# Steps of a cross-attention loop in another order: probabilities turned ahead of attention rows, projection ahead of the weighted sum, residual rows ahead of the division

## The chip, the cores and the metric

The kernel runs on one core of a Trainium2 chip. The metric is the device time of one execution in microseconds (us). Work is divided by hand among the core's engines: TensorE multiplies matrices (the profile calls its matmuls PE and its weight loads PEld), VectorE (DVE), ScalarE (ACT) and GpSimd (POOL) compute on elements, SyncE (SP) issues transfers. Each engine works through its own list of instructions in order; semaphores hold it where it needs another engine's result.

## The reference

Input x has 32 sequences of 64 rows with 256 columns. Three blocks follow each other, each with a residual; the change lies in the first.

```python
x = x + xattn(layernorm(x), ctx)      # 16 heads of 16, causal, keys and values from ctx (64 wide)
x = x + attn(layernorm(x))            # 16 heads of 128, 4 key heads, cosine factors
x = x + ffn(layernorm(x))             # rounded activations and weights

def xattn(q, latent, Wq, Wkv, Wout):
    qh, kh, vh = heads(q @ Wq.T), *heads(split(latent @ Wkv.T))
    scores = where(causal, qh @ kh.T / 4, min)
    return merge(softmax(scores) @ vh) @ Wout.T
```

## The kernel before

The 2048 rows are 16 tiles of 128 (two sequences each), in four chunks of four tiles. `phase_1(c, more)` is written once for each of TensorE, VectorE and ScalarE, and treats cross attention as a pipeline over steps j = 0 to 3 of chunk c. Step (c, j) stands for tile n = 4c + j. In one step TensorE does:

- the causal mask and the scores of tile n (L1420, L1427), once VectorE has moved the scores before them out of PSUM (`p1_sh`);
- `transpose_o` of tile n-2: two matmuls that turn its attention rows `on_sb` (L396), after `normalise_o` on VectorE (`p1_on`);
- `transpose_probs` of tile n-1: eight matmuls that turn its probabilities `sc_sb` (L396), after the exponential on ScalarE (`p1_p`);
- a "front" for the chunk ahead: values of this chunk at j = 0 (L1301), keys at j = 1 (L1290), normalised rows turned at j = 2, queries projected at j = 3. In the last chunk it prepares the second attention block: rows at j = 1, keys at j = 2 and 3;
- `attend` of tile n-1: the weighted sum of the values, 32 small matmuls with the turned probabilities `pT_sb` (L1337);
- `project` of tile n-2: six matmuls of the turned attention rows, as a high and a low half `xoT_hi` and `xoT_lo`, with the output weights (L1271 to L1273 with `xwout_hi`).

Each of these results leaves PSUM through another engine. ScalarE copies the turned probabilities (`evacuate_probs`, L662), casts the turned attention rows to their high half (`evacuate_oT`, L666), takes the exponential (L675) and evacuates the fronts (`h_front` and the like). VectorE takes the maximum of the scores (L947), subtracts the high half from the attention rows for their low half (`oT_low`, L909; it appears as `wo_lo<-psum,xoT_hi`, whose space it borrows), shifts the scores by their maximum (L951), divides the weighted sum by its last column (`normalise_o`, L901 and L903) and adds the projection to the residual rows (`add_cross`, L915). At j = 0 it also makes row statistics (L863 to L878), at j = 1 normalised rows (L883), at j = 2 the low half of those rows turned (L893).

The order in which an engine does all this is the order of the code; nothing else schedules it. Behind the loop stand the last turns, weighted sum and projections, mixed with the first queries of the second block; that stretch's code is not touched.

Of the kernel before, what the change touches and what calls it, by code (L numbers as in the profile page):

```python
# [42 lines left out]
CT = 4  # L43
# [34 lines left out]
def build(nc, x, ctxT, x_wqT, x_wkT, x_wvT, x_woutT, a_wq, a_wk, a_wv, a_wo, f_norm, f_wgvT, f_woutT,  # L78
          c_ident, c_causal, c_cosq, c_cosk, out):
    es = ExitStack()  # L80
    with es:
# [237 lines left out]
        def has(c, o):  # L319


            return not isinstance(c, int) or 0 <= c * CT + o < TILES
# [287 lines left out]
        def _(act):  # L610
# [37 lines left out]
            def h_front(c):  # L648
                act.wait_ge(p1_hT, c + 1)
                nc.scalar.copy(hT_hi[:, :, :], bank(2, 2)).then_inc(p1_hi, 1)  # L650

            def h_front_2(c, banks=0):
                act.wait_ge(p2_hT, c + 1)
                nc.scalar.copy(hT_hi[:, :, :], bank(banks, 2)).then_inc(p2_hi, 1)
# [5 lines left out]
            def evacuate_probs(c, o):  # L660
                act.wait_ge(p1_pT, c * CT + o + 1)
                nc.scalar.copy(pT_sb[:, o % 2, :], bank(4, 2)).then_inc(p1_pe, 1)  # L662
# [4 lines left out]

            def phase_1(c, more):
                for j in range(CT):
                    if has(c, j - 2):  # L670
                        evacuate_oT(c, j - 2)
                    if has(c, j - 1):
                        evacuate_probs(c, j - 1)
                    act.wait_ge(p1_sh, c * CT + j + 1)
                    nc.scalar.activation(sc_sb[:, j % 2, :], sc_sb[:, j % 2, :],  # L675
                                         ACT.Exp).then_inc(p1_p, 1)
                    if j == 1 and more:
                        k_front(c + 1)
                    if j == 2 and more:
                        h_front(c + 1)  # L680
                    if j == 1 and not more:
                        h_front_2(0, banks=2)
                    if j == 3 and more:
                        q_front(c + 1)
                    if j == 0 and has(c, -1):
                        v_front(c)
# [165 lines left out]
        def _(dve):  # L852
# [12 lines left out]
            def joined_stats(use, first, n):  # L865
                dve.wait_ge(s_stat, n * 2 * CT + CT)
                nc.vector.memset(carrier[:, 0:1], 0.0)
                for j in range(CT):
                    nc.vector.bn_aggr(mv_c[:, j, :], bn[:, j, :]).then_inc(s_stat, 1)
                dve.wait_ge(s_stat, (n + 1) * 2 * CT)  # L870
                nc.vector.tensor_scalar(veps[:, use, bass.ds(first, CT)], mv_c[:, :, 1],
                                        1.0, EPS, ALU.mult, ALU.add)
                if use == 2:


                    nc.vector.tensor_scalar(veps[:, 3, bass.ds(first, CT)], mv_c[:, :, 1],
                                            1.0 + EPS, EPS * EPS, ALU.mult, ALU.add)
                nc.vector.tensor_scalar(mv[:, bass.ds(first, CT), :], mv_c[:, :, :],  # L878
                                        1.0, None, ALU.mult).then_inc(s_mv, 1)
# [17 lines left out]
            def normalise_o(c, o):  # L897
                n, i = c * CT + o, o % 2
                pv = psum[:, 6, 0:XH * XV].rearrange("p (h v) -> p h v", h=XH)
                dve.wait_ge(p1_o, n + 1)  # L900
                nc.vector.reciprocal(small[:, 2 + i, :], pv[:, :, XD]).then_inc(p1_rc, 1)  # L901
                dve.wait_ge(p1_rc, n + 1)
                nc.vector.tensor_tensor(on_sb[:, i, :].rearrange("p (h v) -> p h v", h=XH),  # L903
                                        pv[:, :, 0:XD], per_head(small[:, 2 + i, :], XD),
                                        ALU.mult).then_inc(p1_on, 1)
# [33 lines left out]
            def phase_1(c, more):  # L939

                first = not has(c, -1)
                for j in range(CT):
                    n, i = c * CT + j, j % 2
                    s = sc_sb[:, i, :].rearrange("p (h k) -> p h k", h=XH)
                    ps = bank(0, 2).rearrange("p (h k) -> p h k", h=XH)
                    dve.wait_ge(p1_s, n + 1)
                    nc.vector.tensor_reduce(small[:, i, :], ps, AX.X, ALU.max).then_inc(p1_mx, 1)  # L947
                    if has(c, j - 2):
                        oT_low(c, j - 2)
                    dve.wait_ge(p1_mx, n + 1)  # L950
                    nc.vector.tensor_tensor(s, ps, per_head(small[:, i, :], SQ),  # L951
                                            ALU.subtract).then_inc(p1_sh, 1)
                    if j == 0 and more:
                        dve.wait_ge(s_x[c + 1], 16)
                        nc.vector.memset(carrier[:, 4 + c:5 + c], 0.0)
                        tile_stats(c * CT + CT)
                    if has(c, j - 1):
                        normalise_o(c, j - 1)
                    if has(c, j - 2):
                        add_cross(c, j - 2)  # L960
                    if j == 0 and more:
                        joined_stats(0, c * CT + CT, 1 if first else 2 * c)
                    if j == 1 and more:
                        dve.wait_ge(s_rstd, 2 if first else 2 * c + 1)
                        normalise(0, c + 1, p1_hn)
                    if j == 2 and more:
                        low_half(p1_hi, p1_lo, 2, c + 1)
                    if j == 0 and not more:
                        dve.wait_ge(s_rstd, CHUNKS)
                        normalise(1, 0, p2_hn)  # L970
                    if j == 1 and not more:
                        low_half(p2_hi, p2_lo, 2, 0)
                    if j >= 2 and not more:
                        evacuate_k(0, j - 2, banks=2)
                    if j == 3 and c == 1:
                        new_rows_stats(0, 3)

# [290 lines left out]
        def _(pe):  # L1268
# [132 lines left out]
            def phase_1(c, more):  # L1401

                for j in range(CT):
# [29 lines left out]
                    if c == 0 and j == 0:  # L1433
                        pe.wait_ge(s_wv, 16 * 2 * KD)
                        v_front(0, banks=2)
                    if has(c, j - 2):
                        transpose_o(c, j - 2)
                    if has(c, j - 1):
                        transpose_probs(c, j - 1)
                    if j == 0 and has(c, -1):  # L1440
                        v_front(c)
                    if j == 1 and more:
# [11 lines left out]
                    if j >= 2 and not more:  # L1454
                        if j == 2:
                            pe.wait_ge(s_pieceused, N_Q_K_V)
                        k_front_2(0, j - 2, banks=2)
                    if has(c, j - 1):
                        attend(c, j - 1)
                    if has(c, j - 2):  # L1460
                        project(c, j - 2)

            spare = on_sb[:, 0, :].bitcast(BF16)
            pe.wait_ge(s_spare, 1)
# [303 lines left out]
```

## Time and profile before

| | |
|---|---|
| median of 3 timed runs | 486.57 us (486.06 to 486.67) |
| the profiled execution | 484.87 us, of which its span 483.1 us |
| TensorE matmuls busy | 467.9 us (97%) |
| VectorE, ScalarE, GpSimd busy | 391.7, 209.6, 200.4 us |
| the touched loop | about 18 to 108 us of the span |

The profile shows one execution. Its busy time of matmuls counts modelled ends, so that TensorE can be busy on paper and still wait. Of a wait the profile names what ended it.

### The profile page before, as it was taken

The numbers are of one execution on the slowest core, as the hardware profiler recorded it, in microseconds if no ns is written. First come the engines' busy times: TensorE is split into PE (matmuls) and PEld (weight loads), VectorE is DVE, ScalarE is ACT, GpSimd is POOL, SyncE is SP. The second block draws the span as 40 slices with busy tenths as digits, with TensorE's granted clock in tenths as the row PEclk, the third lists the DMA queues.
The fourth block names the chain that finished last, engine by engine and source line by source line (L and its number), as shares of the span: only waits on it lengthen the run. The fifth ranks groups of instructions, "written<-read, shape, count | busy, mean of one in ns | idle before, by whom it ended". The sixth has DMA issues, their size and how long they took to land.

```text
span 483.1 us, 11158 instructions
## 1 busy us (share of the span) xinstructions
PE 467.9 (97%) x4672; PEld 383.7 (79%) x4672; DVE 391.7 (81%) x808; ACT 209.6 (43%) x316; POOL 200.4 (41%) x192
## 2 busy tenths in 40 slices
PE   8799999999999999999999999999999999998995
PEld 3577767777788888888888888888888888875564
DVE  5778797775888887878987678899686898799995
ACT  4666556642562331232222333234133222658885
POOL 4343435052000399999540400042400014527896
PEclk9999999999999999999999999999999999999999
DMA  4734343420430011112000000000000000000112
GB/s 120 200 59 141 69 105 74 130 89 1 132 110 1 1 45 43 45 45 56 1 2 2 1 1 0 1 1 2 1 1 1 1 1 1 1 1 23 40 39 78
DMA packets 21346, 20.15 MB, mean 42 GB/s; under 512 B 9136, under 2 KB 17200, under 8 KB 21296
## 3 DMA queue, kind: packets, MB, share of 16 engines
q1 hardware_dynamic: 20832, 18.98, 14.0%
q8 instruction: 37, 0.61, 0.5%
q10 hardware_dynamic: 464, 0.46, 0.3%
q14 instruction: 13, 0.11, 0.1%
HBM read 15.76 MB, written 2.10 MB: 37 GB/s over the span
## 4 chain that ended last, share of the span: by engine, by line
PE 86%; POOL 3%; issue 3%; DVE 3%; ACT 2%; DMA 1%; ACTq 0%; POOLq 0%; DVEq 0%
PE psum L1271 11%; PE psum L1273 10%; PE psum L1272 10%; PE psum L1533 8%; PE psum L396 7%; PE psum L1638 7%; PE psum L1535 6%; PE psum L1537 6%; PE psum L1520 6%; PE psum L1337 3%; PE psum L1558 3%; PE psum L1427 2%; PE psum L1603 2%; ACT pT_sb L662 1%; PE psum L393 1%
## 5 line engine op out<-in xcount | busy, mean ns | idle before, releaser
L1533 PE MATMUL psum<-wo_hi,oT_hi 128*128 128x256 f32 x256 | 77.6, 303 | 0.0
L727 ACT CAST oT_hi<-psum 128x512 fp32r<-128x512 f32 x64 | 34.4, 589 | 95.3 <-PE psum L1520 95.3
L1537 PE MATMUL psum<-wo_hi,oT_lo 128*128 128x256 f32 x256 | 72.0, 281 | 0.0
L1535 PE MATMUL psum<-wo_lo,oT_hi 128*128 128x256 f32 x256 | 72.0, 281 | 0.0
L490 POOL TENSOR_TENSOR rstd<-veps,power 128x4 f32<-128x4 f32 (+1 forms) x11 | 13.8, 1255 | 101.1 <-DVE mv L878 93.6
L831 ACT CAST pT_hi<-psum 128x512 fp32r<-128x512 f32 x32 | 18.8, 587 | 79.3 <-PE psum L396 79.3
L1533 PEld LDWEIGHTS psum<-wo_hi,oT_hi 128*128 128x128 f32 x256 | 48.1, 188 | 4.6
L1271 PE MATMUL psum<-hT_hi,wq_hi 128*128 128x512 f32 x128 | 50.9, 398 | 0.3 <-DVE kT L929 0.3
L1272 PE MATMUL psum<-hT_hi,wq_lo 128*128 128x512 f32 x128 | 50.1, 391 | 0.0
L1273 PE MATMUL psum<-hT_lo,wq_hi 128*128 128x512 f32 x128 | 50.1, 391 | 0.0
L935 DVE TENSOR_TENSOR qT_sb<-psum,cosq 128x512 f32<-128x512 f32 x64 | 43.7, 683 | 7.3 <-PE psum L1273 7.1
L1535 PEld LDWEIGHTS psum<-wo_lo,oT_hi 128*128 128x128 f32 x256 | 48.5, 189 | 0.6
L1537 PEld LDWEIGHTS psum<-wo_hi,oT_lo 128*128 128x128 f32 x256 | 48.1, 188 | 0.0
L1037 DVE TENSOR_TENSOR oT_lo<-psum,oT_hi 128x512 fp32r<-128x512 f32 x64 | 43.4, 682 | 2.4 <-ACT oT_hi L727 1.0
L1638 PE MATMUL psum<-kT,qT_sb 128*64 128x64 f32 x1024 | 36.9, 225 | 0.6 <-DVE qT_sb L935 0.6
L568 POOL TENSOR_TENSOR sc_sb<-sc_sb,norm_w 128x256 f32<-128x256 f32 x16 | 12.2, 771 | 60.5 <-DVE sc_sb L1084 60.5
L1638 PEld LDWEIGHTS psum<-kT,qT_sb 128*64 128x64 f32 x1024 | 32.4, 138 | 5.4 <-issue 1.2
L396 PE MATMUL psum<-ident,sc_sb 128*128 128x128 f32 x256 | 35.8, 273 | 0.5 <-ACT sc_sb L675 0.3
L396 PEld LDWEIGHTS psum<-ident,sc_sb 128*128 128x128 f32 x256 | 30.1, 140 | 5.6 <-DVE sc_sb L1189 0.8
L1170 DVE TENSOR_REDUCE small<-psum 128x8 f32<-128x512 f32 x32 | 22.0, 687 | 14.0 <-PE psum L1638 13.9
L1558 PE MATMUL psum<-wgv,uT_sb 128*128 128x512 bf16 x128 | 31.4, 380 | 0.3 <-DVE hid L1107 0.3
L544 POOL TENSOR_SCALAR stage<-stage,winv 128x512 f32<-128x512 f32 x12 | 24.2, 2013 | 12.5 <-DVE winv L1063 12.5
(166 smaller groups left out, 1166.1 us busy)
## 6 DMA issues: line engine op xcount, KB each, us to landing
stage<-a_wq SPq DMA_DIRECT2D x8, 256.0 KB, 3.1
stage<-a_wo SPq DMA_DIRECT2D x8, 256.0 KB, 2.7
wgv<-f_wgvT SPq DMA_DIRECT2D x4, 512.0 KB, 3.8
stage<-f_wgvT SPq DMA_DIRECT2D x8, 256.0 KB, 2.6
out<-xres SPq DMA_DIRECT2D x16, 128.0 KB, 1.7
xres<-x SPq DMA_DIRECT2D x3, 512.0 KB, 4.9
kbd<-kraw SPq DMA_DIRECT2D x48, 32.0 KB, 2.1
wdown<-f_woutT SPq DMA_DIRECT2D x4, 256.0 KB, 4.2
```

The costliest lines, as they stand in the source:

```text
L396: return nc.tensor.matmul(dst, src, idn, start=True, stop=True, is_transpose=True)
L727: nc.scalar.copy(o_rows(oT_hi, s, e), bank(4 + e).rearrange("p (t h q) -> p t h q", t=2, h=GH)).then_inc(p2_oh, 1)
L935: nc.vector.tensor_tensor(qT2[:, h % 2, :, :], bank(h % 2).rearrange("p (b k) -> p b k", b=CB), per_batch(cosq), ALU.mult).then_inc(p2_qe, 1)
L1037: nc.vector.tensor_tensor(o_rows(oT_lo, s, e), bank(4 + e).rearrange("p (t h q) -> p t h q", t=2, h=GH), f32(o_rows(oT_hi, s, e)), ALU.sub ...
L1271: nc.tensor.matmul(dst, w_hi, m_hi, start=k == 0, stop=False)
L1272: nc.tensor.matmul(dst, w_lo, m_hi, start=False, stop=False)
L1273: return nc.tensor.matmul(dst, w_hi, m_lo, start=False, stop=k == nk - 1)
L1533: nc.tensor.matmul(y, oT_hi[:, s, h, cs], wo_hi[:, a, :], start=a == 0 and t % 2 == 0, stop=False, skip_group_check=True)
L1535: nc.tensor.matmul(y, oT_hi[:, s, h, cs], wo_lo[:, a, :], start=False, stop=False, skip_group_check=True)
L1537: last = nc.tensor.matmul(y, oT_lo[:, s, h, cs], wo_hi[:, a, :], start=False, stop=a == AH - 1, skip_group_check=True)
L1558: last = nc.tensor.matmul(bank(banks + h), uT_sb[:, t % SLOTS, k * P:(k + 1) * P], wgv[:, k, c0 + h * HALF:c0 + (h + 1) * HALF], start=k = ...
L1638: last = nc.tensor.matmul(psum[e * SQ:(e + 1) * SQ, 3, b * SQ:(b + 1) * SQ], qT2[:, e, b, :], kT[:, i // 2, b * SQ:(b + 1) * SQ], start=Tr ...
```

## The change

Four orders change, in three copies of `phase_1`; no instruction is added or left out. On ScalarE the copy of the turned probabilities goes ahead of the cast of the attention rows, and the cast of the turned normalised rows (`h_front`, `h_front_2`) ahead of the exponential. On VectorE the statistics and the residual rows go ahead of the division, which becomes the last work of a step but for the new rows' statistics. On TensorE the probabilities are turned ahead of the attention rows, and the projection stands ahead of the weighted sum. The pieces of the diff are in this order: ScalarE, VectorE (two), TensorE (two).

```diff
             def phase_1(c, more):
                 for j in range(CT):
+                    if has(c, j - 1):
+                        evacuate_probs(c, j - 1)
                     if has(c, j - 2):
                         evacuate_oT(c, j - 2)
-                    if has(c, j - 1):
-                        evacuate_probs(c, j - 1)
+                    if j == 2 and more:
+                        h_front(c + 1)
+                    if j == 1 and not more:
+                        h_front_2(0, banks=2)
                     act.wait_ge(p1_sh, c * CT + j + 1)
                     nc.scalar.activation(sc_sb[:, j % 2, :], sc_sb[:, j % 2, :],
                                          ACT.Exp).then_inc(p1_p, 1)
                     if j == 1 and more:
                         k_front(c + 1)
-                    if j == 2 and more:
-                        h_front(c + 1)
-                    if j == 1 and not more:
-                        h_front_2(0, banks=2)
...
                         tile_stats(c * CT + CT)
-                    if has(c, j - 1):
-                        normalise_o(c, j - 1)
+                    if j == 0 and more:
+                        joined_stats(0, c * CT + CT, 1 if first else 2 * c)
                     if has(c, j - 2):
                         add_cross(c, j - 2)
-                    if j == 0 and more:
-                        joined_stats(0, c * CT + CT, 1 if first else 2 * c)
...
+                    if has(c, j - 1):
+                        normalise_o(c, j - 1)
                     if j == 3 and c == 1:
                         new_rows_stats(0, 3)
...
+                    if has(c, j - 1):
+                        transpose_probs(c, j - 1)
                     if has(c, j - 2):
                         transpose_o(c, j - 2)
-                    if has(c, j - 1):
-                        transpose_probs(c, j - 1)
...
+                    if has(c, j - 2):
+                        project(c, j - 2)
                     if has(c, j - 1):
                         attend(c, j - 1)
-                    if has(c, j - 2):
-                        project(c, j - 2)
```

TensorE in step (0, 2), before; `on_sb` are attention rows, `sc_sb` probabilities, `hn` the next chunk's rows:

```order
 L1427 MATMUL psum<-kbd,qT_sb 64x256 x8
 L396 MATMUL psum<-ident,on_sb 128x128 x2
 L396 MATMUL psum<-ident,sc_sb 128x128 x8
 L396 MATMUL psum<-ident,hn 128x128 x8
 L1337 MATMUL psum<-vbd,pT_sb 64x34 x16
 L1271 MATMUL psum<-xwout_hi,xoT_hi 128x256
 L1272 MATMUL psum<-xwout_hi,wo_lo 128x256
 L1273 MATMUL psum<-wo_lo,xoT_hi 128x256
```

The same place in the changed kernel:

```order
 L1427 MATMUL psum<-kbd,qT_sb 64x256 x8
 L396 MATMUL psum<-ident,sc_sb 128x128 x8
 L396 MATMUL psum<-ident,on_sb 128x128 x2
 L396 MATMUL psum<-ident,hn 128x128 x8
 L1271 MATMUL psum<-xwout_hi,xoT_hi 128x256
 L1272 MATMUL psum<-xwout_hi,wo_lo 128x256
 L1273 MATMUL psum<-wo_lo,xoT_hi 128x256
```

The two turns change places, and the projection, of which three of the six matmuls are shown, has moved from behind the weighted sum (L1337) to ahead of it.

ScalarE over steps (0, 2) and (0, 3), before:

```order
 L666 CAST xoT_hi<-psum 128x256
 L662 COPY pT_sb<-psum 128x1024
 L675 ACTIVATE sc_sb<-sc_sb 128x1024
 L650 CAST hT_hi<-psum 128x1024
 L666 CAST xoT_hi<-psum 128x256
```

And in the changed kernel, where the exponential's line has become L679:

```order
 L662 COPY pT_sb<-psum 128x1024
 L666 CAST xoT_hi<-psum 128x256
 L650 CAST hT_hi<-psum 128x1024
 L679 ACTIVATE sc_sb<-sc_sb 128x1024
 L662 COPY pT_sb<-psum 128x1024
```

The cast of the attention rows stands behind the copy, and the cast of the turned rows ahead of the exponential.

VectorE in step (2, 0), where statistics are made, and at the start of (2, 1), as a piece of the difference:

```order
 L863 BN_STATS bn<-xres 128x6 x4
-L901 RECIPROCAL small<-psum 128x16
-L903 TENSOR_TENSOR on_sb<-psum,small 128x256
-L915 TENSOR_TENSOR xres<-xres,psum 128x256
-L867 MEMSET carrier 128x1
-L869 BN_AGGR mv_c<-bn 128x2 x4
-L871 TENSOR_SCALAR veps<-mv_c 128x4
-L878 TENSOR_SCALAR mv<-mv_c 128x8
-L947 TENSOR_REDUCE small<-psum 128x16
-L909 TENSOR_TENSOR wo_lo<-psum,xoT_hi 128x256
-L951 TENSOR_TENSOR sc_sb<-psum,small 128x1024
```

The division (L901, L903) stood ahead of the residual rows (L915) and the statistics (L867 to L878); in the changed kernel it stands behind both, directly ahead of the next maximum (L947).

## Rows read from the trace of the kernel before

**Rows 1.** The page: busy us (share of the span) of TensorE and the others.

```profile
PE 467.9 (97%) x4672; PEld 383.7 (79%) x4672; DVE 391.7 (81%) x808; ACT 209.6 (43%) x316; POOL 200.4 (41%) x192
```

**Rows 2.** Stretches (1, 0), (2, 0), (2, 1), (0, 3), (2, 3), (3, 2); columns in the header.

```profile
core 0: us, PE busy (x) PEld busy (x) DVE busy (x) ACT busy (x) POOL busy (x), PEclk, DMA share, GB/s
36.98:42.55 5.57, 5.50 (x101) 4.31 (x100) 4.61 (x11) 2.89 (x4) 0.00 (x0) 1.00 0.68 190
60.94:66.52 5.58, 5.51 (x102) 4.32 (x102) 5.40 (x19) 1.80 (x3) 1.01 (x1) 1.00 0.41 84
66.52:72.83 6.31, 5.57 (x73) 3.75 (x72) 5.90 (x18) 5.00 (x7) 4.15 (x5) 1.00 0.45 127
29.57:36.98 7.41, 7.41 (x82) 5.63 (x82) 4.92 (x7) 4.49 (x6) 2.42 (x3) 1.00 0.37 51
78.42:85.66 7.24, 7.24 (x82) 5.63 (x82) 4.92 (x7) 4.33 (x6) 2.33 (x3) 1.00 0.42 79
96.81:102.61 5.80, 5.80 (x75) 4.48 (x74) 4.92 (x7) 3.28 (x4) 4.84 (x6) 1.00 0.29 93
```

**Rows 3.** Timeline of step (2, 2): start, us, engine, line, [idle before, releaser].

```profile
72.83 0.11 PEld L1420 LDWEIGHTS psum<-causal_bf,ident_bf 64*64 64x64 bf16 x4
...
74.04 0.20 PEld L396 LDWEIGHTS psum<-ident,on_sb 128*128 128x128 f32 x2 [0.39 <-issue]
...
74.21 0.90 PEld L396 LDWEIGHTS psum<-ident,sc_sb 128*128 128x128 f32 x8
...
74.51 0.37 ACT L666 CAST xoT_hi<-psum 128x256 fp32r<-128x256 f32 x1 [0.72 <-PE psum L396]
74.72 1.22 DVE L947 TENSOR_REDUCE small<-psum 128x16 f32<-128x1024 f32 x1
...
75.19 1.04 PE L396 MATMUL psum<-ident,hn 128*128 128x128 f32 x8
75.39 1.01 ACT L662 COPY pT_sb<-psum 128x1024 f32<-128x1024 f32 x1 [0.50 <-PE psum L396]
...
75.85 0.41 DVE L909 TENSOR_TENSOR wo_lo<-psum,xoT_hi 128x256 fp32r<-128x256 f32 x1
76.18 1.21 DVE L951 TENSOR_TENSOR sc_sb<-psum,small 128x1024 f32<-128x1024 f32 x1
76.45 1.01 PEld L1337 LDWEIGHTS psum<-vbd,pT_sb 128*64 128x64 f32 x32 [0.47 <-ACT pT_sb L662]
...
77.43 1.06 ACT L675 ACTIVATE sc_sb<-sc_sb 128x1024 f32<-128x1024 f32 x1 [1.03 <-DVE sc_sb L951]
77.51 0.19 PEld L1271 LDWEIGHTS psum<-xwout_hi,xoT_hi 128*128 128x128 f32 x1
...
77.63 0.26 DVE L901 RECIPROCAL small<-psum 128x16 f32<-128x16 f32 x1 [0.23 <-PE psum L1337]
...
78.39 1.00 ACT L650 CAST hT_hi<-psum 128x1024 fp32r<-128x1024 f32 x1
78.42 0.11 PEld L1420 LDWEIGHTS psum<-causal_bf,ident_bf 64*64 64x64 bf16 x4
```

**Rows 4.** Timeline behind the loop: ScalarE's copy and cast, VectorE's subtraction.

```profile
109.40 1.01 ACT L662 COPY pT_sb<-psum 128x1024 f32<-128x1024 f32 x1 [1.65 <-PE psum L396]
...
110.31 0.38 ACT L666 CAST xoT_hi<-psum 128x256 fp32r<-128x256 f32 x1
...
110.72 0.42 DVE L909 TENSOR_TENSOR wo_lo<-psum,xoT_hi 128x256 fp32r<-128x256 f32 x1 [1.17 <-ACT xoT_hi L666]
```

**Rows 5.** Timeline of step (0, 3): a TensorE load that waits for VectorE.

```profile
30.73 1.23 DVE L893 TENSOR_TENSOR hT_lo<-psum,hT_hi 128x1024 fp32r<-128x1024 f32 x1 [0.64 <-ACT hT_hi L650]
...
32.01 0.19 PEld L1271 LDWEIGHTS psum<-hT_hi,xwq_hi 128*128 128x128 f32 x1 [0.17 <-DVE hT_lo L893]
```

**Rows 6.** Timeline of step (2, 1): the first turn waits for the division.

```profile
68.45 0.20 PEld L396 LDWEIGHTS psum<-ident,on_sb 128*128 128x128 f32 x2 [1.12 <-DVE on_sb L903]
```

**Rows 7.** Timeline, last projection of step (3, 3) and the turns behind it.

```profile
107.51 0.19 PEld L1271 LDWEIGHTS psum<-xwout_hi,xoT_hi 128*128 128x128 f32 x1
...
108.22 0.90 PEld L396 LDWEIGHTS psum<-ident,sc_sb 128*128 128x128 f32 x8
```

## The prediction, made before the changed kernel ran

> **What bounds the kernel now.** I read first the page's busy times: TensorE is busy for 467.9 us, 97% of the span [rows 1], so whatever lengthens TensorE's own sequence lengthens the kernel. All edits lie in the loop of cross attention, so I then cut that loop into its steps, each from the first weight load of the causal mask to the next one [rows 2]. A step is called (c, j), chunk and tile. From (0, 2) to (3, 3) there are fourteen. Eight of them last 5.57 to 5.59 us ((1, 0) and (2, 0) stand for them, 5.57 and 5.58); the odd ones are (2, 1) with 6.31, the three with the query projection, of which the first and the last are shown, 7.41 and 7.24 (7.22 between them), (3, 2) with 5.80, and (3, 3), which has no next mask load and ends with the next turns, 102.61 to 108.22, 5.61 [rows 2, 7]. Third, the timeline of one ordinary step, (2, 2), gives the chain inside it [rows 3]. Times here are counted from the step's start at 72.83:
>
> - 1.21: the turns of the attention rows begin, 1.38: those of the probabilities. Then come the turns of the next chunk's rows, the "front" of this step, whose matmuls end at 76.23, that is 3.40.
> - 2.56: ScalarE starts to copy the turned probabilities, 1.18 after their first weight load; the copy takes 1.01.
> - 3.62: the weighted sum starts, 0.05 after the copy. So TensorE stands for 0.22. In steps whose front is that of keys or values, the front ends within 0.1 of this point.
> - 1.06 later the projection starts, 0.91 after that the next step. 3.62 + 1.06 + 0.91 = 5.59, the step.
>
> The small cast of the attention rows (0.37) is done at 2.05 already: ScalarE does it while the probabilities are still being turned, and VectorE's subtraction for the low half (0.41, at 3.02) is over long before the projection asks for it at 4.68. That cover is what the change touches.
>
> **The change part by part.** No instruction is added or dropped; all of it is order.
>
> *Probabilities ahead of attention rows, on TensorE and ScalarE.* The copy can begin at 1.21 + 1.18 = 2.39. But the cast now stands behind the copy in ScalarE's order. The kernel has this order once already, after the loop: copy at 109.40, cast at 110.31, subtraction at 110.72 [rows 4]. So copy to cast is 0.91, cast to subtraction 0.41. The subtraction takes 0.41, and a TensorE load that waits for VectorE starts 0.05 after its end (subtraction over at 31.96, load at 32.01) [rows 5]. The projection can therefore not start before 2.39 + 0.91 + 0.41 + 0.46 = 4.17.
>
> *Projection ahead of the weighted sum.* It is now the projection for which TensorE comes at about 3.4 to 3.6, and it waits until 4.17; before, the weighted sum waited until 3.62. The stall of 0.22 grows to about 0.77. What follows costs what it did: projection to a next instruction on half arrays 0.91, weighted sum to the next load 1.06 [rows 3]. New ordinary step: 4.17 + 0.91 + 1.06 = 6.14.
>
> Against this: eight steps x (6.14 - 5.58) = +4.48. Step (2, 1) now holds a stall of 1.12 in which all turns stand behind the late attention rows [rows 6]; in the new order the probabilities go first and the vector delay ends before the subtraction is due, so it too becomes 6.14: -0.17. Step (3, 2) has a longer front (its six matmuls on keys), which ends near 3.8, still before 4.17: 6.14 - 5.80 = +0.34.
>
> *The subtraction delays the softmax.* VectorE is in order, and the shift of the scores stands behind the subtraction. It starts 0.33 after it (76.18 against 75.85, [rows 3]), so at 3.71 + 0.33 = 4.04, ends at 5.25, and the exponential runs from 5.29 to 6.35. In an ordinary step the next turns of probabilities are due at 6.14 + 1.21 = 7.35: covered. After step (3, 3) no scores follow, the turns come at once, and they need the exponential: 6.35 + 0.05 = 6.40 instead of 5.61, +0.79. In the three steps with the query projection, that front is long enough to hide the cast, but ScalarE scales the queries behind the exponential. A copy of that size starts 0.96 after the exponential's start and takes 1.00 (77.43 and 78.39, [rows 3]): 5.29 + 0.96 + 1.00 + 0.05 = 7.30 to the next scores. Against 7.41, 7.22 and 7.24 that is +0.03 in all.
>
> *Division last on VectorE, residual rows and statistics ahead.* The weighted sum starts at 4.17 + 0.91 = 5.08. The reciprocal came 1.18 after it before (77.63 against 76.45), so 6.26 now, and the short division behind it follows at once. TensorE asks for it behind the next probabilities, after 7.35 + 0.87. It costs nothing, its cover is over 1 us; past that, each microsecond late would cost one. In the statistics steps (1, 0) and (2, 0) VectorE is busy 4.61 and 5.40 [rows 2] and gains an idle stretch of about 1.1 before the subtraction, so the next step's maximum starts up to 0.9 late. It takes 1.22 [rows 3] and would end by about 3.5, before 3.71, when the cast releases the subtraction. Taken as nothing; the other end is a rival below.
>
> *Rounded rows (h_front, h_front_2) ahead of the exponential.* Those turns end at 3.40, the cast at 3.67, the copy of 1.00 at 4.7, and the exponential is not due before 5.29. Nothing; without that cover up to 0.6 in each of four steps.
>
> SyncE's and GpSimd's orders stay; their waits for row sums and context move with the chunks, which grow from 24 to 25.7 us, so the spreading of keys has more time.
>
> Sum: 4.48 - 0.17 + 0.34 + 0.79 + 0.03 = +5.47 us. The profiled execution takes 484.87 us (span 483.1 and 1.77 around it), so 490.3 for one like it. The three timed runs have a median of 486.57, which is 1.70 more; on that footing **492.0 us**. Behind the loop TensorE is busy without a break that this could fill, so I let nothing be won back.
>
> One bound is open: how soon the weighted sum's loads may follow the projection. Behind the loop the next loads for the whole array stand 0.71 after the projection's first (107.51, 108.22) [rows 7]; those for half arrays stand 0.91 after it [rows 3], a gap of 0.20. The weighted sum loads half arrays too, so I take 0.91; the other end is 0.71. The Trainium skill, "TensorE: Matmul & The Clock Gate", section "Architectural detail: the array is 16× 32×32, not 1× 128×128", says that TensorE can pull weight loads ahead of matmuls in flight, while ScalarE and VectorE are strictly first in, first out. By that rule the gap could go (the sum would be 3.5, rival D), and ScalarE could not save the cast.
>
> **Rivals.** What a measurement of this kernel can tell from no change is about 0.2%, 1.0 us.
>
> A, faster. The probabilities are released 0.17 earlier and the wait ahead of the weighted sum goes. If the projection's operands were there when the front ends, four steps would save 0.22, the others up to 0.05, and (2, 1) its 0.73: about -1.9, 484.7. It decides when copy, cast and subtraction end by 3.4 instead of 4.17, so when the copy kept ScalarE for under 0.2 instead of 0.91. The copy and the cast behind the loop [rows 4] speak against it. Chance 0.04.
>
> B, no change: the projection's wait just takes the place of the other, the chain being 0.5 shorter than its rows make it [rows 4, 5]. 486.6, chance 0.05.
>
> C, slower still. VectorE becomes the bound in and behind the statistics steps: stalls like that of (2, 1), 0.73 over an ordinary step, in (1, 1), (2, 1) and one more. For it speaks that VectorE is busy 5.40 of 5.58 in (2, 0), against it that the late maximum hides behind copy and cast. +2.2 on top: 494.2, chance 0.12.
>
> D, the gap behind the projection vanishes: ten steps x 0.20 = 2.0 less, 490.0. Against it stands the mask load of 78.42. The Trainium skill's rule on loads pulled ahead (the page named above) speaks for it. Chance 0.08.
>
> The forecast itself, 490.8 to 493.3 for small misses of its five links: 0.71.
>
> **How the numbers follow.** The range holds the forecast and the most part of C and D: 489.8 to 494.3. Faster 0.04 (A), same 0.05 (B), slower 0.91 (the rest).
>
> **What would show it.** In the changed profile: copy at 2.4 of an ordinary step and cast 0.9 behind it; the projection's first load at 4.2, released by VectorE's subtraction; no wait ahead of the weighted sum; steps of 6.1; the query steps still near 7.3, with their end set by ScalarE; after (3, 3) turns that wait for the exponential; the stretch behind the loop as long as before. I am wrong if the cast runs before the copy is over, or if the maximum of (1, 1) or (2, 1) ends after the cast.

## The result, and the profile after

The changed kernel takes 490.8 us in the median of four runs (490.29 to 491.95), beside 486.62 for the kernel before on the same chip (486.06 to 486.83): a ratio of 1.0094, 95% interval 1.0076 to 1.0112. It is slower, by 3.7 to 5.5 us. The profiled execution took 490.29 us with a span of 488.5, which is 5.42 us more than before, and 5.4 in the span.

The page, busy us of each engine as in [rows 1]:

```profile
PE 467.7 (96%) x4663; PEld 383.8 (79%) x4672; DVE 392.0 (80%) x808; ACT 208.7 (43%) x316; POOL 200.4 (41%) x192
```

No engine works more or less than it did: TensorE 467.7 us against 467.9. All of the loss is TensorE standing. The stretches by step, cut as in [rows 2], stand in this order: (1, 0), (2, 0), (2, 1), (2, 2), (2, 3), (3, 2), and at last (3, 3), up to the turns behind it.

```profile
core 0: us, PE busy (x) PEld busy (x) DVE busy (x) ACT busy (x) POOL busy (x), PEclk, DMA share, GB/s
37.87:43.97 6.10, 5.51 (x101) 4.32 (x101) 4.22 (x9) 2.14 (x3) 0.00 (x0) 1.00 0.69 209
63.42:69.52 6.10, 5.51 (x100) 4.33 (x100) 5.99 (x21) 2.14 (x3) 1.89 (x3) 1.00 0.57 148
69.52:75.61 6.09, 5.58 (x76) 3.74 (x72) 5.53 (x18) 4.40 (x6) 3.84 (x4) 1.00 0.27 87
75.61:81.71 6.10, 5.36 (x81) 4.33 (x77) 4.99 (x10) 4.17 (x6) 4.20 (x5) 1.00 0.22 59
81.71:88.97 7.26, 7.08 (x84) 5.68 (x80) 4.53 (x8) 3.46 (x5) 1.45 (x2) 1.00 0.33 47
101.16:107.25 6.09, 5.87 (x78) 4.47 (x74) 4.86 (x8) 2.34 (x4) 3.77 (x4) 1.00 0.40 126
107.25:113.61 6.36, 5.95 (x79) 4.48 (x75) 4.64 (x9) 2.56 (x4) 0.00 (x0) 1.00 0.02 7
```

Ten of the fourteen steps are 6.09 to 6.10 long now, those that were 5.57 to 5.59 and the odd ones (2, 1) and (3, 2) too; the query steps take 7.26 or 7.27, the last one 6.36. Over the fourteen steps that is 89.10 us against 84.23, +4.87. The granted clock is 1.00 throughout. The timeline of step (2, 2), as in [rows 3]:

```profile
75.61 0.11 PEld L1420 LDWEIGHTS psum<-causal_bf,ident_bf 64*64 64x64 bf16 x4
...
76.58 0.42 DVE L903 TENSOR_TENSOR on_sb<-psum,small 128x256 f32<-128x256 f32 x1
76.82 0.86 PEld L396 LDWEIGHTS psum<-ident,sc_sb 128*128 128x128 f32 x8 [0.39 <-issue]
...
77.64 0.25 PEld L396 LDWEIGHTS psum<-ident,on_sb 128*128 128x128 f32 x2
77.95 1.01 ACT L662 COPY pT_sb<-psum 128x1024 f32<-128x1024 f32 x1 [1.23 <-PE psum L396]
77.97 1.04 PE L396 MATMUL psum<-ident,hn 128*128 128x128 f32 x8
78.87 0.37 ACT L666 CAST xoT_hi<-psum 128x256 fp32r<-128x256 f32 x1
79.12 1.03 ACT L650 CAST hT_hi<-psum 128x1024 fp32r<-128x1024 f32 x1
79.27 0.42 DVE L909 TENSOR_TENSOR wo_lo<-psum,xoT_hi 128x256 fp32r<-128x256 f32 x1 [1.08 <-ACT xoT_hi L666]
79.61 1.22 DVE L951 TENSOR_TENSOR sc_sb<-psum,small 128x1024 f32<-128x1024 f32 x1
79.75 0.19 PEld L1271 LDWEIGHTS psum<-xwout_hi,xoT_hi 128*128 128x128 f32 x1 [0.98 <-DVE wo_lo L909]
80.65 1.01 PEld L1337 LDWEIGHTS psum<-vbd,pT_sb 128*64 128x64 f32 x32
80.86 1.06 ACT L679 ACTIVATE sc_sb<-sc_sb 128x1024 f32<-128x1024 f32 x1 [0.70 <-DVE sc_sb L951]
81.71 0.11 PEld L1420 LDWEIGHTS psum<-causal_bf,ident_bf 64*64 64x64 bf16 x4
```

Counted from 75.61: copy at 2.34, cast at 3.26, subtraction at 3.66, projection at 4.14, weighted sum at 5.04, end at 6.10. TensorE's front matmuls end at 3.40, and its projection then waits for L909, which waits for the cast, which stands behind the copy. The weighted sum waits for nothing. The waits for that subtraction, 18 to 118 us (us in total, times, longest); the eleven are the steps without a query projection:

```profile
PEld psum L1271 <- DVE wo_lo L909: 9.8, 11, 1.3
PE psum L1271 <- DVE wo_lo L909: 5.6, 11, 0.7
```

### The profile page after: what moved, and what is told of

It is laid out like the page before. It is cut to its first block, busy times and chain, and to the rows that moved or that the text cites. A ratio compares the mean times of both kernels' runs of the same rounds, so it can differ in the third digit from the quotient of the medians.

```text
span 488.5 us, 11149 instructions
## 1 busy us (share of the span) xinstructions
PE 467.7 (96%) x4663; PEld 383.8 (79%) x4672; DVE 392.0 (80%) x808; ACT 208.7 (43%) x316; POOL 200.4 (41%) x192
## 4 chain that ended last, share of the span: by engine, by line
PE 82%; ACT 5%; DVE 4%; issue 3%; POOL 3%; DMA 1%; SPq 0%; ACTq 0%; POOLq 0%; DVEq 0%
PE psum L1271 11%; PE psum L1273 10%; PE psum L1272 10%; PE psum L1533 7%; PE psum L1638 7%; PE psum L396 7%; PE psum L1535 6%; PE psum L1537 6%; PE psum L1520 6%; PE psum L1558 3%; PE psum L1337 3%; ACT pT_sb L662 2%; PE psum L1427 2%; PE psum L1603 2%; DVE wo_lo L909 1%
## 5 line engine op out<-in xcount | busy, mean ns | idle before, releaser
L1558 PE MATMUL psum<-wgv,uT_sb 128*128 128x512 bf16 x119 | 30.0, 379 | 0.9 <-DVE hid L1107 0.3
L544 POOL TENSOR_SCALAR stage<-stage,winv 128x512 f32<-128x512 f32 x12 | 24.2, 2016 | 12.9 <-DVE winv L1063 12.9
```

Source lines behind the costliest of these rows:

```text
L1558: last = nc.tensor.matmul(bank(banks + h), uT_sb[:, t % SLOTS, k * P:(k + 1) * P], wgv[:, k, c0 + h * HALF:c0 + (h + 1) * HALF], start=k = ...
```

## The experiments

The reason put forward (theory T): the loss is ScalarE's order, since the small cast now waits out a copy that it does not need. The rival (R1): it is the projection ahead of the weighted sum, which costs whatever ScalarE does. A second one (R2): VectorE's division at the end is what stands late. All kernels compute the whole reference. Each ratio is to the kernel before on the same chip, with its 95% interval.

**1. The changed kernel with ScalarE's old order.**

```diff
+                    if has(c, j - 2):
+                        evacuate_oT(c, j - 2)
                     if has(c, j - 1):
                         evacuate_probs(c, j - 1)
-                    if has(c, j - 2):
-                        evacuate_oT(c, j - 2)
```

> The changed kernel with one thing undone: on ScalarE the cast of the attention rows stands ahead of the copy of the probabilities again; TensorE's and VectorE's new orders stay. Theory (the cast queued behind the copy is the whole cost): the cast starts at 2.5 of a step, the subtraction at about 2.9, the projection is no longer waited for and starts when the front ends, 3.4 to 3.6; ordinary steps take 5.4 to 5.6, the query steps 7.0, the stall of step (2, 1) is gone, and the time is 484 to 485.5 us, below both kernels. Rival (the new order of projection and weighted sum, or the late division, costs by itself): steps stay at 5.9 or more and the time at 489 or more.

485.69 us, 1.0003 (0.9988 to 1.0018): the whole loss is gone, but the gain on the kernel before that was expected did not come. Timeline of its step (2, 2):

```profile
74.12 0.11 PEld L1420 LDWEIGHTS psum<-causal_bf,ident_bf 64*64 64x64 bf16 x4
...
76.67 0.37 ACT L666 CAST xoT_hi<-psum 128x256 fp32r<-128x256 f32 x1 [1.45 <-PE psum L396]
76.94 1.02 ACT L662 COPY pT_sb<-psum 128x1024 f32<-128x1024 f32 x1
77.08 0.42 DVE L909 TENSOR_TENSOR wo_lo<-psum,xoT_hi 128x256 fp32r<-128x256 f32 x1
77.55 0.19 PEld L1271 LDWEIGHTS psum<-xwout_hi,xoT_hi 128*128 128x128 f32 x1 [0.28 <-DVE wo_lo L909]
78.46 1.01 PEld L1337 LDWEIGHTS psum<-vbd,pT_sb 128*64 128x64 f32 x32
```

The projection starts at 3.43 instead of 4.14, and this step takes 5.40, less than any before. T stands: with the new orders of TensorE and VectorE kept, nothing is lost. So inside the whole change neither R1 nor R2 costs by itself; alone, in the kernel before, each part does (experiment 3). But the sum of the fourteen steps is 84.43, no better than 84.23: what the ordinary steps win, step (1, 2) gives back with 7.07, (2, 0) with 6.33 and (2, 1) with 5.96. In (1, 2) the culprit is GpSimd, which splits weights ahead of the reciprocal root that the rows wait for:

```profile
47.05 1.27 POOL L500 TENSOR_TENSOR wq_lo<-stage,wq_hi 128x512 fp32r<-128x512 f32 x1
48.28 1.01 POOL L490 TENSOR_TENSOR rstd<-veps,power 128x4 f32<-128x4 f32 x1
49.33 1.38 DVE L883 TENSOR_SCALAR hn<-xres,mv,rstd 128x256 f32<-128x256 f32 x4 [2.10 <-POOL rstd L490]
...
51.39 0.20 PEld L396 LDWEIGHTS psum<-ident,on_sb 128*128 128x128 f32 x2 [1.58 <-DVE on_sb L903]
```

**2. The dose: the copy in two halves, the cast between them** (to the changed kernel). The helper `evacuate_probs` now copies the half it is given, waits ahead of the first and signals behind the second; behind the loop both halves are called in a row. The call in the loop:

```diff
...
                     if has(c, j - 1):
-                        evacuate_probs(c, j - 1)
+                        evacuate_probs(c, j - 1, 0)
                     if has(c, j - 2):
                         evacuate_oT(c, j - 2)
+                    if has(c, j - 1):
+                        evacuate_probs(c, j - 1, 1)
```

> The changed kernel with ScalarE's copy of the probabilities cut in two halves and the cast of the attention rows between them. Theory (each 0.1 us that the cast is late lengthens a step by 0.1): a half copy keeps the cast back 0.5 instead of 0.91, the projection starts at 3.7 instead of 4.13, ordinary steps take 5.7 instead of 6.10, query steps 7.0, the turns after (3, 3) come at 6.0. That is about 3.5 us below the changed kernel, so 0.1 to 0.4% above the kernel before. Rival (the price is not that of the cast's lateness, or halves have their own): less than 1.5 us below the changed kernel.

486.67 us, 1.0019 (1.001 to 1.0027). Its timeline, step (3, 3):

```profile
107.32 0.59 ACT L663 COPY pT_sb<-psum 128x512 f32<-128x512 f32 x1 [2.13 <-PE psum L396]
...
107.81 0.38 ACT L669 CAST xoT_hi<-psum 128x256 fp32r<-128x256 f32 x1
...
108.07 0.61 ACT L663 COPY pT_sb<-psum 128x512 f32<-128x512 f32 x1
...
108.22 0.42 DVE L915 TENSOR_TENSOR wo_lo<-psum,xoT_hi 128x256 fp32r<-128x256 f32 x1 [0.65 <-ACT xoT_hi L669]
```

The cast stands 0.49 behind the start of what is ahead of it, not 0.92, and ordinary steps fall from 6.10 to 5.67, by the same 0.43. The length of such a step follows the distance from copy to cast one for one. Not all steps do: (1, 2), (2, 0) and (2, 2) take 6.33, 6.33 and 6.55, as other waits for VectorE come to light there, as in experiment 1, and the fourteen sum to 85.89.

**3. Each part alone, to the kernel before.** Turns and copy ahead:

```diff
-                    if has(c, j - 2):
-                        evacuate_oT(c, j - 2)
                     if has(c, j - 1):
                         evacuate_probs(c, j - 1)
+                    if has(c, j - 2):
+                        evacuate_oT(c, j - 2)
...
-                    if has(c, j - 2):
-                        transpose_o(c, j - 2)
                     if has(c, j - 1):
                         transpose_probs(c, j - 1)
+                    if has(c, j - 2):
+                        transpose_o(c, j - 2)
```

> The kernel before with one part of the change alone: probabilities turned and copied ahead of the attention rows, on TensorE and ScalarE; the weighted sum still stands ahead of the projection. Theory: the projection comes at 4.5 and finds the low half (due at 4.1), so TensorE does not wait there; what is left is the softmax, 1.1 us later in every step, which costs 0.8 after step (3, 3) and makes VectorE late in and behind the statistics steps; step (2, 1) loses its stall. 486.5 to 490 us, 488 likeliest. Rival (the late low half costs TensorE wherever it stands): 490.8 us and waits ahead of the projection.

489.0 us, 1.0067 (1.0054 to 1.008). The steps with values as their front and those with the next rows take 5.44 and 5.36, less than before: with the weighted sum first, TensorE has work while the cast waits. The loss comes by the subtraction that holds up the softmax. The steps (1, 1), (2, 1) and (3, 1) take 5.90 to 5.92, the query steps rise to 8.1; its timeline in (2, 3):

```profile
81.66 1.22 DVE L893 TENSOR_TENSOR hT_lo<-psum,hT_hi 128x1024 fp32r<-128x1024 f32 x1 [1.08 <-ACT hT_hi L650]
...
82.93 0.19 PEld L1271 LDWEIGHTS psum<-hT_hi,xwq_hi 128*128 128x128 f32 x1 [0.86 <-DVE hT_lo L893]
```

The rounded rows stand behind a late exponential here. (3, 2) takes 6.77 and (3, 3) 6.35. So the total was about as expected, its place in part another.

Projection ahead of the weighted sum:

```diff
-                    if has(c, j - 1):
-                        attend(c, j - 1)
                     if has(c, j - 2):
                         project(c, j - 2)
+                    if has(c, j - 1):
+                        attend(c, j - 1)
```

> The kernel before with one part of the change alone: the projection ahead of the weighted sum on TensorE. Theory: the low half is there at 3.4 of a step, so the projection itself is never waited for; but the weighted sum ends 0.8 later than before and VectorE's residual rows, normalised rows and low half stand behind the division that needs it, so the next maximum comes late in two of four steps: gains of 0.15 in some steps, losses up to 0.4 in others, 485.5 to 487.5 us. Rival (the swap on TensorE is what costs): about the changed kernel's 490.8 us.

489.05 us, 1.0066 (1.0045 to 1.0087), 1.5 to 3.5 us more than expected. The waits of this kernel, 18 to 118 us:

```profile
PEld psum L396 <- DVE on_sb L903: 7.0, 15, 0.7
PEld psum L1271 <- DVE wo_lo L909: 6.9, 8, 1.3
```

The projection was to be waited for never; it was eight times, up to 1.3, since VectorE's subtraction came late. The weighted sum now ends a step, and the division, whose turns still come first in the next, is what they wait for in all fifteen. I had left that out, but in most of them it costs little: 0.46, where TensorE stands 0.39 anyway [rows 3]. The loss lies in a few steps, (2, 2) with 7.54, (2, 0) with 6.66 and (0, 2) with 6.27 above all; in (2, 2) VectorE also waited for GpSimd's root, 1.51. So R1 is not nothing by itself: with the other orders as they were, the projection ahead costs 3.2 us.

VectorE's part, the division last and the statistics and residual rows ahead of it:

```diff
-                    if has(c, j - 1):
-                        normalise_o(c, j - 1)
+                    if j == 0 and more:
+                        joined_stats(0, c * CT + CT, 1 if first else 2 * c)
                     if has(c, j - 2):
                         add_cross(c, j - 2)
-                    if j == 0 and more:
-                        joined_stats(0, c * CT + CT, 1 if first else 2 * c)
...
+                    if has(c, j - 1):
+                        normalise_o(c, j - 1)
```

> The kernel before with one part of the change alone: VectorE's statistics and residual rows ahead of the division. Theory: the residual rows wait for a projection that ends at 5.7 of a step, the division comes after them and after the front's rows, at 7.5 to 7.8, while TensorE turns attention rows first, at 6.8 (5.58 + 1.21): a stall of about 1 us in eight or nine steps, 493 to 496 us. Rival (the late division is harmless, as it was reckoned inside the whole change): 486.6 us.

503.69 us, 1.0365 (1.0336 to 1.0395), 8 to 11 more than expected. TensorE turns the attention rows first in this kernel, so every late division stops it: the fifteen waits for `on_sb` sum to 22.6 us. Stretches (2, 0) and (2, 1):

```profile
66.36:72.17 5.81, 5.59 (x101) 4.32 (x100) 5.59 (x20) 1.40 (x3) 1.82 (x3) 1.00 0.55 151
72.17:83.29 11.12, 8.34 (x72) 5.65 (x72) 6.57 (x17) 6.37 (x7) 3.95 (x4) 0.69 0.18 48
```

Step (2, 1) lasted 11.12 at a mean granted clock of 0.69, step (3, 1) 10.96 at 0.84. That part, a slower clock, no theory had in it, nor stalls as long as the 3.23 and 4.40 in these two.

Rounded rows ahead of the exponential:

```diff
                         evacuate_probs(c, j - 1)
+                    if j == 2 and more:
+                        h_front(c + 1)
+                    if j == 1 and not more:
+                        h_front_2(0, banks=2)
                     act.wait_ge(p1_sh, c * CT + j + 1)
...
-                    if j == 2 and more:
-                        h_front(c + 1)
-                    if j == 1 and not more:
-                        h_front_2(0, banks=2)
```

> The kernel before with one part of the change alone: on ScalarE the cast of the turned normalised rows ahead of the exponential. Theory: the turns end at 3.4 of a step, ScalarE is free from 3.6 until the exponential is due at 4.6, so the cast fits but for 0.1; the low half of these rows comes about 0.5 earlier, which can only shorten (0, 3), where the query projection waited 0.17. Within 0.5 us of the kernel before. Rival (the cast holds back the exponential and costs): 1 us or more slower.

485.06 us, 0.9989 (0.9975 to 1.0003): nothing that can be told from no change. (0, 3) takes 7.22 instead of 7.41, the others what they did.

**4. Two parts taken out of the changed kernel.** The exponential ahead of the rounded rows again:

```diff
-                    if j == 2 and more:
-                        h_front(c + 1)
-                    if j == 1 and not more:
-                        h_front_2(0, banks=2)
                     act.wait_ge(p1_sh, c * CT + j + 1)
...
+                    if j == 2 and more:
+                        h_front(c + 1)
+                    if j == 1 and not more:
+                        h_front_2(0, banks=2)
```

> The changed kernel with the exponential ahead of the cast of the turned normalised rows again (one of its edits undone). Reckoned inside the prediction as an edit that costs nothing where it stands and up to 0.6 in four steps where not. With the subtraction late, the exponential ends at 6.35 and the cast of the rows at 7.3, their low half at 8.5 and the division behind it at 9.2, while TensorE wants the attention rows at 8.2 and the low half at 8.4: 0.5 to 1.2 us more in three or four steps, 492.5 to 495 us. Rival (no cost): the changed kernel's time.

494.3 us, 1.0171 (1.0155 to 1.0187), the query steps 7.98 or 7.99. Timeline of step (2, 3):

```profile
84.92 0.99 ACT L650 CAST hT_hi<-psum 128x1024 fp32r<-128x1024 f32 x1
...
85.94 1.23 DVE L893 TENSOR_TENSOR hT_lo<-psum,hT_hi 128x1024 fp32r<-128x1024 f32 x1 [1.67 <-ACT hT_hi L650]
...
87.84 0.20 PEld L396 LDWEIGHTS psum<-ident,on_sb 128*128 128x128 f32 x2 [0.98 <-DVE on_sb L903]
```

The low half of the rows is late, the division behind it too, and the turns wait 0.98. The fourteen steps take 91.99, 2.89 more than in the changed kernel. The edit that gives nothing alone saves this much where the late cast of the attention rows delays the exponential.

VectorE's old order (division first, then residual rows, then statistics):

```diff
+                    if has(c, j - 1):
+                        normalise_o(c, j - 1)
-                    if j == 0 and more:
-                        joined_stats(0, c * CT + CT, 1 if first else 2 * c)
                     if has(c, j - 2):
                         add_cross(c, j - 2)
+                    if j == 0 and more:
+                        joined_stats(0, c * CT + CT, 1 if first else 2 * c)
...
-                    if has(c, j - 1):
-                        normalise_o(c, j - 1)
```

> The changed kernel with VectorE's old order: the division ahead of residual rows and statistics. Theory: the weighted sum ends at 6.2 now, so the division holds the rest back by up to 1 us, but the next subtraction is not due before 3.7 of the next step, and the maximum ahead of it ends in time: within 1 us of the changed kernel. Rival (VectorE's order is what keeps the changed kernel from being slower, as the run with the late division alone cost 17 us in the other direction): 3 us or more above the changed kernel.

491.27 us, 1.0113 (1.0095 to 1.013), the fourteen steps 89.83. By the intervals that is the changed kernel's time. R2 falls a second time: in the changed kernel, where `on_sb` is wanted last, it costs nothing where the division stands; in the kernel before, where the turns of `on_sb` come first, it costs 18 us.

**5. What experiment 1 left lying.** To kernel 1, GpSimd's root ahead of the first weight split in its middle chunks:

```diff
+                    if i == 0 and 0 < c < CHUNKS - 1:
+                        inv_root(0, c + 1, 2 * c + 1)
                     split(c * CHUNK_PIECES + i)
...
-                        inv_root(0, c + 1, max(2 * c, 1) + 1)
+                        if c == 0:
+                            inv_root(0, 1, 2)
```

> The run with the cast ahead of the copy, and on GpSimd the row factors (rstd) of the next chunk ahead of the first weight slice of a chunk, which had kept VectorE's normalised rows 2.1 us late in step (1, 1). Theory: the stall of 1.6 in (1, 2) goes, and part of that in (2, 1); 1.5 to 2.2 us below the run with the cast first, so 0.3 to 0.5% below the kernel before. Rival (that stall is made by VectorE's own load): no difference from the run with the cast first.

485.12 us, 0.9985 (0.9975 to 0.9995), less than the 0.3 to 0.5% expected. (1, 2) falls from 7.07 to 5.99, but (2, 1) rises to 6.69. To that kernel, the statistics of the new rows at the top of step (1, 3), where VectorE is idle:

```diff
+                    if j == 3 and c == 1:
+                        new_rows_stats(0, 3)
                     if j == 0 and more:
...
-                    if j == 3 and c == 1:
-                        new_rows_stats(0, 3)
```

> The run with cast and row factors first, and the new rows' statistics of step (1, 3) moved into the idle stretch of VectorE that lies behind the shift of the scores there (2.0 us of work, 2.2 us of idle). Theory: VectorE comes on time in (2, 0) and (2, 1), which took 0.9 and 0.5 more than their neighbours: 1.0 to 1.5 us below that run, 0.35 to 0.5% below the kernel before. Rival (VectorE's lateness there comes from elsewhere): no difference.

484.68 us, 0.9974 (0.9962 to 0.9987), the lowest ratio of all, 1.4 us below the kernel before where 1.7 to 2.4 were expected: (2, 0) falls to 5.44, (2, 1) to 5.53, the fourteen steps to 82.00. Its profile loses 2.06 again ahead of the first of them (26.05 against 23.99), of which 1.52 in step (0, 1) at a lower granted clock (last section), so that the span falls by only 0.3; that the medians differ by 1.4 is what counts. The same move alone, in the kernel before:

> The kernel before with nothing but those statistics moved into VectorE's idle stretch of step (1, 3). Theory: the stall of 1.1 in (2, 1) is gone and the step takes 5.6 instead of 6.31: 0.7 us below the kernel before, 0.15%. Rival: no difference.

485.74 us, 0.9999 (0.9985 to 1.0013), no gain. (2, 1) falls from 6.31 to 5.58 as expected, but (2, 3) takes 8.20 instead of 7.24. In (2, 2) VectorE waits 1.07 for GpSimd's root, which has not moved along with the shorter step; maximum, exponential, cast and low half of the rows are late in turn, and TensorE waits for the last of them:

```profile
81.62 0.19 PEld L1271 LDWEIGHTS psum<-hT_hi,xwq_hi 128*128 128x128 f32 x1 [0.97 <-DVE hT_lo L893]
```

## Why the prediction was right, and what it had wrong

**The chain** held link by link: copy at 2.34 (reckoned 2.39), cast 0.92 behind it (0.91), subtraction 0.40 behind that (0.41), projection 0.48 later (0.46), at 4.14 (4.17), released by L909 as said. Experiments 1 and 2 show it to be the cause: at copy-to-cast distances of 0.92, 0.49 and with the cast first, an ordinary step takes 6.10, 5.67 and 5.40.

**The term of the loop that is off in size** is the first link: first turn of the probabilities to the copy took 1.13 (76.82 to 77.95), not 1.18. I had taken it from a step in which the two turns of the attention rows go first. The other links differ by 0.01 or 0.02, to either side, so that 0.04 or 0.05 lands in each of ten steps (6.09 or 6.10, not 6.14), in the query steps (7.26, not 7.30) and in the last (6.36, not 6.40): 0.60 in all, and the loop's sum is +4.87 where +5.47 was reckoned. That the profiled execution took 490.29 where 490.3 was reckoned is luck: 0.52 of the difference arose ahead of the first changed step (first mask load of (0, 2) at 24.51 instead of 23.99) and made up for the 0.60. It was there before step (0, 1), and which work it was I did not follow up; the kernels above start (0, 2) anywhere from 24.2 to 26.5.

**The 1.70 for the footing** was off by more. I added it because the three timed runs of the kernel before had a median that much above its profiled execution; of the changed kernel the median, 490.8, is only 0.5 above its own. So the medians differ by 4.2, not 5.5, and the forecast of 492.0 is 1.2 too high, nearly all of it by this term. What sets it stays open.

**The odd steps** went as said: (2, 1) lost its stall of 1.12 and became ordinary, (3, 2) became 6.09 although its front is longer, the query steps end with a wait for ScalarE's scaled queries (0.29 ahead of the mask load at 88.97), and after (3, 3) the turns wait for the exponential:

```profile
113.61 0.86 PEld L396 LDWEIGHTS psum<-ident,sc_sb 128*128 128x128 f32 x8 [0.30 <-ACT sc_sb L679]
```

The stretch behind the fourteen steps takes 374.9 us, as before: nothing was won back.

**Rounded rows, costed at nothing,** cost nothing where they stand. But I named "up to 0.6 in each of four steps" as what they would cost without cover, and did not ask what the change would cost without this edit: 2.89 us, by experiment 4.

**Division last, "its cover is over 1 us":** the cost of nothing held, the cover did not. In (2, 2) `on_sb` is ready at 1.39 (77.00) and wanted at 2.03 (77.64): 0.64. The reciprocal starts 1.74 behind the weighted sum in step (2, 1), not 1.18, since the next rows stand ahead of it on VectorE; I took the interval from a step without them. Two steps ran out of cover, (0, 2) and (1, 1), and (2, 1) had none to spare:

```profile
26.86 0.20 PEld L396 LDWEIGHTS psum<-ident,on_sb 128*128 128x128 f32 x2 [0.29 <-DVE on_sb L903]
...
46.34 0.20 PEld L396 LDWEIGHTS psum<-ident,on_sb 128*128 128x128 f32 x2 [0.32 <-DVE on_sb L903]
```

Both still took 6.1, because the later wait for L909 takes such a delay in. So "past that, each microsecond late would cost one" was wrong too: the first few tenths cost nothing.

**The rivals.** A wanted the projection's operands there when the front ends; experiment 1 comes nearest to it (3.43), and even there stalls elsewhere ate the gain. B wanted a chain half a microsecond shorter; experiment 2 is nearly that kernel, and came within 0.2%. C did not occur, but by little: VectorE is busy 5.99 of 6.10 in (2, 0), without the idle stretch that I gave it, and its maximum there ended at 67.15, the cast at 67.04. In the steps that I had named, it waited for the cast behind the maximum for another 0.20 in (1, 1) and 0.45 in (2, 1). D fell: from the projection's first load to the weighted sum's it is 0.90 (79.75 to 80.65), where the same projection is followed by whole-array loads after 0.71 [rows 7]. The Trainium skill, "TensorEngine Tiling (Array Packing)", section "Key Properties", says that a change of the tiling mode drains TensorE; the 0.19 between these two agrees with it, and loads pulled ahead, the Trainium skill's rule in the prediction, did not close it.

## What to carry to other kernels

When two instructions change places on an in-order engine, look at which is short and what waits for it: a cast of 0.37 us behind a copy of 1.01 cost TensorE half a microsecond in most steps, at equal busy times everywhere. Price each part of such a change in the order in which the others leave it: the same edit of the division cost nothing here and 18 us alone, and moving the rounded rows gave nothing alone and 2.9 us here. After a stall is taken away, find the next one before counting the gain; three of them took all of it in experiment 1.

## What the runs showed of the hardware that was not expected

**A VectorE instruction was held for the whole of a GpSimd instruction.** Timeline of the kernel with GpSimd's root ahead (experiment 5, first kernel):

```profile
47.56 2.50 DVE L886 TENSOR_SCALAR hn<-xres,mv,rstd 128x256 f32<-128x256 f32 x4
47.65 1.29 POOL L500 TENSOR_TENSOR wq_lo<-stage,wq_hi 128x512 fp32r<-128x512 f32 x1
...
68.39 1.28 POOL L500 TENSOR_TENSOR wkv_lo<-stage,wkv_hi 128x512 fp32r<-128x512 f32 x1
68.40 1.30 DVE L874 TENSOR_SCALAR veps<-mv_c 128x4 f32<-128x4 f32 x1
```

An instruction on four numbers a row that takes 0.17 elsewhere took 1.30, and ended at 69.70, 0.03 after GpSimd's at 69.67; the four normalisations took 2.50 instead of 1.38. The Trainium skill, "SBUF — State Buffer", section "Who interferes with whom", calls the shared port pair an exclusive lock, held for a whole instruction, which `tensor_scalar` can contend for; the trace agrees. It is why moving the root ahead gained less than the stall that it removed: in experiment 1 the same instruction met a shorter one of GpSimd and took 0.57, and the turns in (2, 1) waited 0.47 for the division, here 1.20.

**TensorE's clock fell in two long stalls, and in four traces without one.** In the kernel with the division last alone, timeline of step (2, 1):

```profile
76.22 0.29 PEld L396 LDWEIGHTS psum<-ident,on_sb 128*128 128x128 f32 x2 [3.23 <-DVE on_sb L903]
...
76.71 1.91 PE L396 MATMUL psum<-ident,sc_sb 128*128 128x128 f32 x8
```

TensorE stood for 3.23 us, and the clock granted from 75.50 to 81.50 was 0.50, the lower of the two levels of 2.4 and 1.2 GHz; the eight turns took 1.91 instead of 1.04, and the step's mean was 0.69. In (3, 1) it stood for 4.40 and the clock was at the same level from 110.50 to 113. The waits of up to 1.3 in the changed kernel left it at 1.00. What the clock cost can be estimated from the steps: an ordinary step of 5.58, with the stall beyond the usual 0.39 added, would be 8.42 for (2, 1) and 9.59 for (3, 1), where 11.12 and 10.96 were measured. So the clock took about 4 us of that experiment, half of what it lies above its expectation; the rest is that the stalls themselves were longer.

The clock also fell with no such stall. Step (0, 1), whose order on TensorE no kernel here changes, took 4.82 us at a granted clock of 1.00 in the kernel before and in the changed one, but 6.32 to 6.34 at a mean of 0.73 in the traces of four others (projection ahead alone, rounded rows ahead alone, the exponential ahead, and the statistics early in experiment 5), behind the same waits of 1.97 and 0.75. So two traces can differ by 1.5 us by this alone, and steps are compared here by their own length. The timed executions left no traces, only their mean clocks: beside the last three experiments, seven of the kernel before with a mean clock of 0.996 took 486.5 to 487.6 us, twenty-one with 0.998 or more 484.9 to 486.6. So a lower clock goes with the longer ones, but does not account for all their scatter.
